# A graph network on one core: next layer's root product folded into its first sums, and one gathered tile in 48 loaded row by row instead of one in 64

### What is the reference?

```python
def rgcn_conv(x, src, dst, etype, W, root, bias):
    n = x.shape[0]
    r = W.shape[0]
    xw = jnp.einsum('nd,rdo->rno', x, W)
    seg = etype * n + dst
    counts = jax.ops.segment_sum(jnp.ones(src.shape, dtype=x.dtype), seg, num_segments=r * n)
    norm = 1.0 / jnp.maximum(counts[seg], 1.0)
    msg = xw[etype, src] * norm[:, None]
    agg = jax.ops.segment_sum(msg, dst, num_segments=n)
    return agg + x @ root + bias
...
res = x @ res_w + res_b
h = jax.nn.relu(rgcn_conv(x, src, dst, edge_type, W1, root1, b1))
h = res + jax.nn.relu(h)
h = jax.nn.relu(rgcn_conv(h, src, dst, edge_type, W2, root2, b2))
h = res + jax.nn.relu(h)
h = jax.nn.relu(rgcn_conv(h, src, dst, edge_type, W3, root3, b3))
h = res + jax.nn.relu(h)
```

### What was edited?

In the last steps of layers 0 and 1 the new `h`, which is already transposed, is multiplied with the root matrix of the next layer, and ScalarE writes the product plus bias into that layer's `sums` (`next_sums`). Layers 1 and 2 so have no load of `before`, no transposition and root product of it, and no separate addition; the clearing of `next_sums` at the start of layers 0 and 1 goes too. The spell shrinks from 16 groups to 12 and the replaced tile is that of group 8 of each, so 16 tiles a layer instead of 12 are loaded by rows, in layers 1 and 2. SyncE issues 6 rows a step and ScalarE 5, and each engine's indices of one step lie in a cell of their own, on a multiple of 32 bytes, within a slot of 64.

```diff
-    SPELL = 16
-    FAR_GROUP = 12
+    SPELL = 12
+    FAR_GROUP = SPELL - SLOTS
     FAR_START = FAR_GROUP + 1
     FAR_TILES = GROUPS // SPELL - 1
     FAR_SLOTS = (0,)
-    FAR_ROWS = P // SPELL
-    HALF_ROWS = FAR_ROWS // 2
+    FAR_SP, FAR_ACT = 6, 5
+    FAR_CELLS = 16
...
             for b in range(SPELL // SLOTS):
                 body(FAR_TILES * (SPELL // SLOTS) + b, FAR_SLOTS if b == far_body else ())
+            for i in range((FAR_TILES + 1) * (SPELL // SLOTS), GROUPS // SLOTS):
+                body(i)
...
-        far_idx = take([FAR_TILES + 1, P], I32, 1)
+        far_idx = take([FAR_TILES + 1, SPELL, FAR_CELLS], I32, 1, 16)
...
+            root_next = None if final else root_all[:, (layer + 1) * P:(layer + 2) * P]
+            FEWER = 0 if first else 6
...
-            def far_rows(issuer, engine, s, k, half):
+            def far_rows(issuer, engine, s, k):
                 at, m = far_tile(s, k)
-                if m is not None:
+                if m is None:
+                    return
+                cell, first_row, n = (0, at * FAR_SP, FAR_SP) if engine == SP else (
+                    FAR_CELLS // 2, SPELL * FAR_SP + at * FAR_ACT, FAR_ACT)
+                n = min(n, P - first_row)
+                if n > 0:
                     if isinstance(s, int) and at == 0 and m == 1:
-                        issuer.wait_ge(far_known, 32)
+                        issuer.wait_ge(far_known, 64)
                     _, nodes = nc.values_load_multi_w_load_instructions(
-                        far_idx[0:1, bass.ds(m, 1), at * FAR_ROWS + half * HALF_ROWS:at * FAR_ROWS + (half + 1) * HALF_ROWS], engines=[engine], min_val=0, max_val=N - 1,
+                        far_idx[0:1, bass.ds(m, 1), at, cell:cell + n], engines=[engine], min_val=0, max_val=N - 1,
                         skip_runtime_bounds_check_because="an edge's source is a node")
                     if at == 0 and (not isinstance(m, int) or m > 1):
                         issuer.wait_ge(far_copied, m - 1)
                     for r, v in enumerate(nodes):
-                        e = at * FAR_ROWS + half * HALF_ROWS + r
-                        issuer.dma_start(far[e:e + 1, :], table[bass.ds(v, 1), :]).then_inc(far_landed, 16)
+                        issuer.dma_start(far[first_row + r:first_row + r + 1, :], table[bass.ds(v, 1), :]).then_inc(far_landed, 16)
+
+            def load_far_indices(sp):
+
+                whole, spell = FAR_TILES * SPELL * GROUP * P, FAR_GROUP * GROUP * P
+                for cell, at, n in ((0, spell, FAR_SP), (FAR_CELLS // 2, spell + SPELL * FAR_SP, FAR_ACT)):
+                    sp.dma_start(far_idx[:, 0:FAR_TILES, :, cell:cell + n],
+                                 src[0:whole].rearrange("(a m e) -> a m e", a=1, m=FAR_TILES)[:, :, at:at + SPELL * n]
+                                 .rearrange("a m (q r) -> a m q r", r=n)).then_inc(far_known, 16)
+                    sp.dma_start(far_idx[:, FAR_TILES, :, cell:cell + n],
+                                 src[whole + at:whole + at + SPELL * n].rearrange("(a q r) -> a q r", a=1, r=n)
+                                 ).then_inc(far_known, 16)
...
-                        if paired(s, k, 2):
+                        if first and paired(s, k, 2):
...
-                    run_steps(sp, step, GROUPS, END, *((SLOTS, LEAD) if first else (SPELL, 1, 1)))
+                    run_steps(sp, step, GROUPS, END, *((SLOTS, LEAD) if first else (SPELL, 2, 1)))
...
                             if paired(s, k, 9):
                                 q, _ = ring16(s, k, 9)
                                 pe.wait_ge(h_ready, s - 7)
+                                if not final:
+                                    nc.tensor.matmul(banks[3][:, 2 * P:3 * P], root_next, h_t[:, q, :],
+                                                     start=not (first and paired(s, k, 5)), stop=True, skip_group_check=True)
                                 last = nc.tensor.transpose(banks[2][:, P:2 * P], h_t[:, q, :], ident[:, :])
-                            if paired(s, k, 3):
+                            if first and paired(s, k, 3):
...
-                    if not final:
-                        nc.scalar.activation(next_sums[:, :], ident[:, None, :].to_broadcast([P, NP // P, P]), ACT.Copy, scale=0.0)
-
...
                             if paired(s, k, 10):
                                 q, landed_before = ring16(s, k, 10)
+                                if not final:
+                                    b = pair_base(ACTE, s - 10)
+                                    nc.scalar.activation(next_sums[:, bass.ds(b, P)], banks[3][:, 2 * P:3 * P], ACT.Identity,
+                                                         bias=cols[:, 5 + layer:6 + layer])
...
                             for t, w in enumerate(tile_bases(DVE, j)):
-                                if later(j, 1) or t:
+                                if t == 0 and not first and k % 2 == 0 and later(s, 8):
+                                    dve.wait_ge(h_ready, s - 6)
+                                elif later(j, 1) or t:
                                     dve.wait_ge(merged, j * GROUP + t)
...
-                            dve.wait_ge(cluster_copied, s - 3)
-                            nc.vector.tensor_tensor(sum_t[:, q, :], sums[:, bass.ds(w, P)], root_t[:, q, :], ALU.add).then_inc(summed, 2)
-                            dve.wait_ge(summed, s - 5)
+                            if first:
+                                dve.wait_ge(cluster_copied, s - 3)
+                                nc.vector.tensor_tensor(sum_t[:, q, :], sums[:, bass.ds(w, P)], root_t[:, q, :], ALU.add
+                                                        ).then_inc(summed, 2)
+                                dve.wait_ge(summed, s - 5)
```

More of the change, by code:

```diff
@@ L87, in build_gnn @@
     FAR_SLOTS = (0,)
-    FAR_ROWS = P // SPELL
-    HALF_ROWS = FAR_ROWS // 2
-    assert GROUPS % SPELL == 0 and FAR_GROUP % SLOTS == 0 and (FAR_TILES * SPELL + FAR_GROUP + 1) * GROUP * P <= E
+    FAR_SP, FAR_ACT = 6, 5
+    FAR_CELLS = 16
+    assert FAR_GROUP % SLOTS == 0 and (FAR_TILES * SPELL + FAR_GROUP + 1) * GROUP * P <= E
+    assert max(FAR_SP, FAR_ACT) <= FAR_CELLS // 2 and SPELL * FAR_SP + SPELL * FAR_ACT >= P
     BLOCKS = -(-(TILES + GROUP * SLOTS) // P)
@@ L188, in carve, with take @@
             at = [0]
-            def take(shape, dt=F32, parts=P):
+            def take(shape, dt=F32, parts=P, align=1):
+                at[0] += -at[0] % align
                 n = 1
@@ L1280, in step @@
                             if isinstance(s, int) and s == 0:
[L1281 to L1287, removed]
-                        if paired(s, k, 2):
+                                load_far_indices(sp)
+                            far_rows(sp, SP, s, k)
+                        if first and paired(s, k, 2):
                             q, _ = ring16(s, k, 2)
@@ L1302, in step @@
                             b = pair_base(SP, s - END)
-                            sp.wait_ge(ln_done if final else cluster_copied, s - END + 2 if final else s - 4)
+                            sp.wait_ge(ln_done if final else cluster_copied, s - END + 2 if final else s - 4 - FEWER)
                             if later(s, END + 2):
@@ L1339, in step @@
                                         pe.wait_ge(row_landed[t], 16 * (u + 1) if isinstance(m, int) and not m else
-                                                   16 * (m * own + u + 2) if isinstance(m, int) else (s - k) * own + 16 * (u + 2))
+                                                   16 * (m * own + u + 2) if isinstance(m, int) else m * (16 * own) + 16 * (u + 2))
                                 last = nc.tensor.matmul(banks[c][:, t * P:(t + 1) * P], rows[:, slot * GROUP + t, :],
@@ L1366, in step @@
                             last.then_inc(window_done, 2)
[L1367 to L1372, removed]
+                        if k % 2 == 1 and (first and (paired(s, k, 3) or paired(s, k, 5)) or paired(s, k, 9)):
+                            if later(s, 5 + FEWER):
+                                pe.wait_ge(cluster_copied, s - 3 - FEWER)
+                            if first and paired(s, k, 5):
                                 q, _ = ring16(s, k, 5)
[L1374 to L1378, removed]
+                                nc.tensor.matmul(banks[3][:, 0:P], root_here, before_t[:, q, :], start=True, stop=True,
+                                                 skip_group_check=True)
+                                last = nc.tensor.matmul(banks[3][:, P:2 * P], resw_sb[:, :], before_t[:, q, :], start=False,
+                                                        stop=True, skip_group_check=True)
                             if paired(s, k, 9):
@@ L1387, in step @@
                             last.then_inc(cluster_done, 2)
-                    run_steps(pe, step, GROUPS, 9, *((SLOTS, LEAD) if first else (SPELL, 1, 1)))
```

(34 more changed lines are left out.)

### Where does the old version spend its time?

One profiled execution on the slowest core, in us unless ns is written; L12 is line 12 of the kernel. 1 busy time (PEld: TensorE's weight loads), 2 busy tenths in 40 slices (PEclk: granted clock), 3 DMA queues, 4 the chain that ended last, 5 costly groups with the idle time before them and its releaser, 6 DMA issues. The chain is left out here.

```text
span 4353.8 us, 103839 instructions
## 1 busy us (share of the span) xinstructions
PE 3212.8 (74%) x18290; PEld 2648.7 (61%) x18290; DVE 2689.6 (62%) x10870; ACT 1497.6 (34%) x4322; POOL 3184.2 (73%) x3374
## 2 busy tenths in 40 slices
PE   5888888888667777777767776777766676777766
PEld 4656556665456666666656665666655666666655
DVE  5888887888766666666654444444444565555555
ACT  4766776666522222222221211212121222222222
POOL 5777777777377777777767777777776777777775
PEclk7887887778778787787877778777787778777787
DMA  6333333333222222222222222222222222222222
GB/s 172 99 98 98 98 95 97 99 97 98 59 67 70 70 70 69 69 70 69 69 59 66 67 68 66 67 68 66 67 68 60 72 75 73 75 72 74 74 72 63
DMA packets 372990, 337.76 MB, mean 78 GB/s; under 512 B 168547, under 2 KB 305737, under 8 KB 372810
## 3 DMA queue, kind: packets, MB, share of 16 engines
q0 software_dynamic: 105600, 216.24, 19.2%
q1 hardware_dynamic: 262760, 118.37, 10.4%
q10 hardware_dynamic: 4450, 1.48, 0.1%
HBM read 303.22 MB, written 32.45 MB: 77 GB/s over the span
## 5 line engine op out<-in xcount | busy, mean ns | idle before, releaser
L781 POOL DMA_INDIRECT rows<-h_tab,idx_stage x2469 | 2343.7, 949 | 798.8 <-issue 667.2
L1341 PE MATMUL bank<-arena,rows 128*128 128x128 f32 x4992 | 1093.8, 333 | 868.8 <-DMA rows<-h_tab,idx_stage 793.1
L1341 PEld LDWEIGHTS bank<-arena,rows 128*128 128x128 f32 x4992 | 789.1, 215 | 1127.7 <-DMA rows<-h_tab,idx_stage 953.2
L1363 PE MATMUL bank<-arena,w_all 128*128 128x128 f32 x4992 | 995.1, 383 | 3.0 <-ACT arena L1411 3.0
L781 POOL DMA_INDIRECT rows<-q_tab,idx_stage x831 | 795.5, 957 | 259.4 <-issue 234.1
L810 ACT CAST idx_stage<-src_c 128x4 int32 (+1 forms) x832 | 159.0, 191 | 2339.5 <-PE bank L1341 1895.8
L1363 PEld LDWEIGHTS bank<-arena,w_all 128*128 128x128 f32 x4992 | 952.3, 293 | 7.6 <-ACT arena L1411 3.1
L1517 DVE TENSOR_TENSOR acc<-acc,bank 128x16 f32 x2496 | 430.0, 172 | 622.9 <-PE bank L1363 346.0
L1498 DVE TENSOR_SCALAR arena<-iota_row,arena 128x128 f32<-128x128 f32 x1664 | 486.2, 369 | 15.2
L1411 ACT COPY arena<-bank 128x512 f32<-128x512 f32 x624 | 360.8, 578 | 0.1
L912 PE MATMUL bank<-ident,rows 128*128 128x128 f32 x832 | 205.8, 327 | 151.3 <-DMA rows<-q_tab,idx_stage 131.9
(11 more groups left out here) (204 smaller groups left out, 3840.7 us busy)
## 6 DMA issues: line engine op xcount, KB each, us to landing
rows<-h_tab,idx_stage POOLq DMA_INDIRECT x2469
arena<-reset_tab SPq DMA_DIRECT2D x104, 256.0 KB
arena<-h_tab SPq DMA_DIRECT2D x416, 64.0 KB
arena<-h_tab SPq DMA_DIRECT2D x1536, 0.5 KB
arena<-h_tab ACTq DMA_DIRECT2D x1536, 0.5 KB
h_tab<-arena SPq DMA_DIRECT2D x209, 64.0 KB, 2.1
p_ring<-p_tab SPq DMA_DIRECT2D x832, 12.0 KB
arena<-fac_tab SPq DMA_DIRECT2D x832, 0.8 KB
```

The lines of the kernel that those rows point to most:

```text
L781: pool.indirect_dma_start(rows[0:n, t, :], None, table, bass.IndirectOffsetOnAxis(ap=idx_stage[0:n, t:t + 1], axis=0)).then_inc(row_landed ...
L1341: last = nc.tensor.matmul(banks[c][:, t * P:(t + 1) * P], rows[:, slot * GROUP + t, :], onehot[:, c, t, :], start=(t == 0), stop=True, ski ...
L1363: last = nc.tensor.matmul(banks[4 + q][:, 0:2 * GROUP * WINDOW].rearrange("p (t n) -> p t n", n=WINDOW), w_here[:, r * P:(r + 1) * P], z_s ...
```

### How fast was the old version?

| | |
|---|---|
| median of 3 runs | 4355.0 us (4353.43 to 4357.6) |
| the profiled execution's own time | 4355.36 us |
| its span in the profile | 4353.8 us |
| TensorE busy | 3212.8 us (74%) |
| GpSimd busy | 3184.2 us (73%) |
| VectorE busy | 2689.6 us (62%) |
| ScalarE busy | 1497.6 us (34%) |
| mean granted TensorE clock | 0.787 of full speed |

### What was predicted before the run?

It took GpSimd's gathers, 1.25 us each, to bound layers 1 and 2. From 4355.0 us it took 10.0 for 8 fewer gathers and a further 0.5, giving 4344.5 us, range 4339 to 4349.

### What happened to the run time?

About level: a run takes 0.23% less time than it did.

The changed kernel takes 4345.49 us (median of 10 runs, 4340.27 to 4351.0), against 4355.63 us for the kernel before in the same rounds (median of 10, 4353.4 to 4360.42). The ratio is 0.9977, 95% interval 0.9968 to 0.9985: 10.1 us less.

The account below looks back on a forecast made before the run.

Parts of the forecast that it names:

- The main cause: Layers 1 and 2: 16 tiles a layer instead of 12 taken from GpSimd, 8 gathers at 1.25 us, 10.0 us less.
- the folded root product brings nothing in the steady state: Layers 1 and 2: the work folded away comes off engines not on the path, so it was given nothing.
- The step that failed: SyncE's queue in layers 1 and 2: loses the load of `before` and gains two rows; no time was given.
- The rival that it named: Five indices and issue make ScalarE's step 5.3 us against GpSimd's 5.0, kernel about 4459 us; slower had chance 0.04.
- The ends of the layers: Ends of the layers: the change should give or cost a microsecond at most there.
- The clearing of the sums: Start of a layer: hides while GpSimd has 16 gathers staged in advance, 20 us of work, so no gain.

### Why was the prediction right, and where its reasoning failed?

It forecast 4344.5 us (4339 to 4349) and faster; measured were 4345.49 us, 10.1 us less than before, ratio 0.9977 (0.9968 to 0.9985). The number and its mechanism came out, but that the folding is what lets the longer row loads fit was not in the reasoning; that both came in one change was luck for the forecast.

**The main cause** is as it said: in the last two layers GpSimd's gathers of source rows set the pace, at 1.25 us each (900.9 us for 719), and the change takes 8 of them away, 10.0 us. The trace shows 10.8 us less between the first and the last gathers of the two layers, with the pace of a gather unchanged (901.5 us for 720). With all 832 tiles of a layer gathered by GpSimd, 32 gathers more, the two layers took 41.2 us more, 1.29 us each: the term holds for a step four times as large.

**That the folded root product brings nothing in the steady state** held only half. Alone, with one tile loaded by rows in each 16 groups as before, it brought nothing: 4359.95 us, ratio 1.0005 (0.9996 to 1.0014). But the new spell alone (one such tile in each 12 groups, with the root product left in its place) took 4418.7 us, 1.0148 of the kernel before (1.0132 to 1.0163). So the two parts don't add: 0 and +61 us apart, -10 us together. The prediction gave the whole gain to the spell, and the spell alone loses six times as much.

**The step that failed** is the sentence that SyncE loses the load of `before` (the 64 KB of a pair's own rows for the root product) and gains two rows, with no price for either. SyncE gains two rows a step, so four a pair of steps at 0.39 us (six took 2.33 us), 1.6 us, and loses about 0.94 us a pair. The account that was missing is SyncE's: in layer 2, which also loads `skip` (the rows that are added at its end), its pair of steps takes 10.0 us or more when the load stays and from 9.11 us when it goes, against 10.0 us for GpSimd's eight gathers. Over a spell of 12 groups, in which GpSimd has one gather less, SyncE's own work is 64.9 us with the load and 56.0 without, against 58.75. SyncE is then late with both the row-by-row tile and `before`; TensorE waited 231.8 us in 900 for `before`, and GpSimd, which can't refill the ring of gathered tiles, made 666 gathers in the time of 719. Layer 1, which has no `skip`, kept its pace (1020.1 us), though hardly: two spells of SyncE took 119.1 us there (2726.96 to 2846.04), where GpSimd needs 117.5 for its gathers.

The trace of the kernel before had nearly all the numbers for that account. In its layer 2 SyncE waited 89.0 us in 900, 8.1 us in each spell of 16 groups, which are 63 gathers or 78.75 us; its own work was so 4.4 us a step. Two rows more, at 0.38 us (four took it 1.51 us), make 5.2 us a step, where 47 gathers in 12 steps leave 4.9; without the load, at half of 0.94 us a step, it is 4.7. This is an estimate from those rows, but for the 0.94 us, which the kernel before does not show apart.

Two runs show that it is this load and SyncE's time for it, and not the work of the other engines or the bytes. With the new spell, the root product in place and the load alone left out of layer 2, the kernel took 4346.3 us, the time of the changed kernel, though TensorE, ScalarE and VectorE had all their work. With one row of 512 bytes put on SyncE in the changed kernel, where the 64 KB load had stood, layer 2 went from 1020 to 1101 us and the kernel to 4430.9 us, so it is not the bytes. That row came with a wait of its own, whose share was not tried apart; SyncE waited 9.1 us in 900 in all there. The Trainium skill, "Perfetto Trace Analysis", section "DMA Instruction — HWDGE (DVE, Sync)", says that the span of such a DMA in the profile is the time in which the sequencer hands it over, and leaves the movement of the data out. The traces agree: 64 KB show 0.36 us and 512 bytes 0.26 us, and both cost SyncE about a microsecond a pair (0.94 and 1.11 us).

**The rival that it named** was ScalarE: a fifth row could make its step longer than GpSimd's 5.0 us. It did not; its rows took 1.96 us for five, and in layer 1 it still waited 710.2 us of 900 for TensorE. The danger was real, but on the other queue, and only without the folding; that its size came near (61 us lost, 104 forecast) is chance.

**The ends of the layers** were put at a microsecond at most. In the profiled pair of executions the two passages between layers grew by 2.6 and 1.3 us, and the end after the last gather shrank by 2.6 us, a sum of 1.3 us. The end was 24.7, 23.6 and 24.7 us in the three kernels profiled without the folding and 22.1 to 22.8 in the six with it, so that part goes with the folding. The passages of the same program differ by a microsecond between executions (20.0 and 19.0 us), and why they grew was not shown: leaving the root product out of the last pairs gave 19.2 and 17.7 us, which does not tell, and the new spell without any folding had 18.5 and 17.9 us, against 17.5 and 16.8 before.

The clearing of the sums (5.43 us of ScalarE at the start of layer 1) gave nothing that can be seen, as forecast. What the placing of the row indices in slots of 64 bytes does was not tried apart.

### What carries over to other kernels?

- When work is moved from the engine that sets the pace to a queue of DMA issues, price the whole period of that queue: every issue, the gaps between them, which can be longer than the issues, and what happens once in a loop. Here one load of about a microsecond in a period of 10 decided between -10 and +61 us.
- A relief that brings nothing alone can be what another part of the change needs. Before a null part is dropped, look at which queue the other part fills, in the stage that has the most on it (here the last layer, with its extra load).
- The waits of the issuing queue tell its slack before anything is built: here they were 89.0 us in 900 before, 41.2 after, and 9.6 where it became the bound.

### What did the runs show of the hardware?

- A one-row DMA with its address in a register costs SyncE 0.39 us in a run of six; a single one between others costs about 1 us, of which 0.26 to 0.36 us are the issue. The Trainium skill, "DMA: Bandwidth & Descriptors", section "Issuing engines are not separate DMA queues", says that issuing from several engines saves only the sequencer's time to start a DMA, "which is usually small relative to the DMA itself". With the new spell and the load in place these small times together were the bound of layer 2, while the 16 DMA engines were busy 24% of the time.
- Where SyncE is the bound (layer 2, with the load or with one row in its place), it shows a gap of 3.7 to 4.4 us between the store and the next rows once in each 12 steps, at the end of its loop, with no wait recorded (five of 3.72 to 4.08 us between 3600 and 3900 us); its other gaps are 0.5 to 1.5 us. In the changed kernel, where it waits 2.9 us for the copy of `far` in each spell, the gap at the loop's end is 1.5 us. What makes it longer was not shown.
- The granted clock of TensorE in layer 2 (3400 to 4300 us) was 0.74 of full speed in the changed kernel, 0.77 with the new spell and no load, and 0.71 with all tiles gathered, and GpSimd made 719 gathers in each. A lower clock cost nothing where TensorE waits for rows.
- The part ahead of the convolutions, which no run changed, took 1201.1 to 1207.4 us from one profiled execution to another, over half of what the change brings.
